# Two batches at a time in the routed attention of a four-layer kernel

### What is the reference?

```python
DIM, H, DH, NQ, NKV = 128, 8, 64, 64, 128
def heavy_attn(xq, ctx, scores_kv, gamma, Wq, Wkv, Wout, null_kv):
    xq, ctx = _rms(xq, gamma), _rms(ctx, gamma)
    q = (xq @ Wq.T)            # 64 routed queries, 8 heads of 64
    k, v = split(ctx @ Wkv.T)  # 128 routed keys and values
    k = concatenate([nk, k])   # one null key and value per head in front
    v = concatenate([nv, v * scores_kv])
    attn = softmax(einsum('bhid,bhjd->bhij', q, k) * SCALE)
    return einsum('bhij,bhjd->bhid', attn, v) @ Wout.T
...
heavy = heavy_attn(x[br, iq], x[br, ikv], skv, gamma, Wq, Wkv, Wout_h, null_kv)
out = broadcast_to(null_q, (b, n, d))   # tokens without a query get null_q
out = out.at[br, iq].set(heavy * sq)
return out + light
```

### What does the change do?

The heavy stage works on two batches (a pair, m, with its halves h) in one turn. The query projection takes the tokens of both batches in one matmul, and so does the key projection. The queries are no longer laid out with zeros: the scores are taken as tiles of 64 rows and 64 columns, two heads to a PSUM bank. The output projection takes both batches' 128 queries as its columns of weights. The null values go through the output weights once at the start (nvw), and are added by two small matmuls into the output instead of four into the values. The query row of null_q in the scatter goes: null_q is added to x by GpSimd, and taken off the heavy result by VectorE, so that the scatter contracts over 64 rows, one batch in the upper and one in the lower half. The scale of the scores moves into the eviction of the queries, and the negation into the maximum. PSUM holds one bank for the gather (GB), two for contents, output and scatter (XB), two for keys and the first half's scores (KB), two for the second half's scores and the transposes (TB), and one for queries and values (QB); none of them is double-buffered. The output projection of a pair now follows its values in the same turn. The normalisation of the probabilities stays one VectorE multiplication per batch.

Of the diff, cut to its core, the removed lines are left out where they can be read in the kernel above.

```diff
-    c["count"] = np.arange(P, dtype=f).reshape(P, 1)
+    c["count"] = (np.arange(P) % NQ).astype(f).reshape(P, 1)
...
+        M = B // 2
+        GC = NQ + NKV
+        qt = sb("qt", [P, HP, 2, NQ])
+        ot = sb("ot", [P, HP, 2, NQ])
+        hv = sb("hv", [P, E])
+        W_ = ctx.enter_context(nc.psum_tensor(tag + "h_ps", [P, 8, BANK], F32))
+        GB, XB, KB, TB, QB = 0, 1, 3, 5, 7
...
+            def null_rows():
+                for cc in range(2):
+                    for c in (cc, cc + 2):
+                        mm = nc.tensor.matmul(W_[0:HP, QB, cc * E:(cc + 1) * E], K["null_v"][:, HP * c:HP * (c + 1)],
+                                              K["wout_h"][:, c * E:(c + 1) * E], start=c < 2, stop=c >= 2)
+                mm.then_inc(p_w, 1)
+            def gather(m):
+                wait(pe, a_x, m)
+                wait(pe, v_p, m - 1)
+                for h in range(2):
+                    pe.wait_ge(s_y, 2 * m + h + 1)
+                    pe.wait_ge(s_g, 2 * m + h + 1)
+                    at = W_[:, GB, h * GW:(h + 1) * GW]
+                    for j in range(NT):
+                        nc.tensor.matmul(at, yl[:, h, j, :], g[:, h, j, :], start=(j == 0), stop=False)
+                        mm = nc.tensor.matmul(at, yh[:, h, j, :], g[:, h, j, :], start=False, stop=(j == NT - 1))
+                    mm.then_inc(p_g, 1)
+            def queries(m):
+                pe.wait_ge(a_x, m + 1)
+                if m == 0:
+                    pe.wait_ge(v_w, 1)
+                wait(pe, a_ot, m - 1)
+                for c in range(HP):
+                    mm = nc.tensor.matmul(W_[:, QB, c * P:(c + 1) * P], K["wq_h"][:, c * P:(c + 1) * P],
+                                          gx[:, :, 0:NQ], start=True, stop=True)
+                mm.then_inc(p_q, 1)
+            def keys(m):
+                wait(pe, a_e, 2 * m - 1)
+                for c in range(HP):
+                    mm = nc.tensor.matmul(W_[:, KB + c // 2, c % 2 * 2 * NKV:(c % 2 + 1) * 2 * NKV],
+                                          K["wk_h"][:, c * P:(c + 1) * P], gx[:, :, NQ:], start=True, stop=True)
+                    if c % 2:
+                        mm.then_inc(p_k, 1)
+            def contents(m):
+                wait(pe, v_x, m - 1)
+                for h in range(2):
+                    nc.tensor.matmul(W_[:, XB + h, :], gx[:, h, NQ:], K["wv_h"][:], start=True,
+                                     stop=True).then_inc(p_v, 1)
+            def scores(m):
+                if m == 0:
+                    pe.wait_ge(s_iv, 1)
+                pe.wait_ge(a_q, m + 1)
+                pe.wait_ge(a_k, 2 * m + 2)
+                for h in range(2):
+                    if h:
+                        wait(pe, a_p, 2 * m)
+                    for c2 in range(2):
+                        for e in range(2):
+                            for cc in range(2):
+                                r, c = slice(64 * e, 64 * e + 64), 2 * c2 + cc
+                                mm = nc.tensor.matmul(W_[64 * cc:64 * cc + 64, (KB, TB)[h] + e, c2 * K1:(c2 + 1) * K1],
+                                                      qt[r, c, h, :], kt[r, c, h, :], start=True, stop=True)
+                    mm.then_inc(p_r, 1)
+            def turn(m):
+                wait(pe, v_p, m)
+                pe.wait_ge(a_e, 2 * m + 2)
+                for h in range(2):
+                    pe.wait_ge(s_nm, 2 * m + h + 1)
+                    nc.tensor.transpose(W_[0:HP, GB, h * P:(h + 1) * P], pr[:, h, :, NKV], K["ident"][:])
+                    for s in range(HP):
+                        mm = nc.tensor.transpose(W_[:, TB + h, s * P:(s + 1) * P], pr[:, h, s, 0:NKV], K["ident"][:])
+                    mm.then_inc(p_n, 1)
+            def values(m):
+                pe.wait_ge(a_v, 2 * m + 2)
+                if m + 1 < M:
+                    pe.wait_ge(a_q, m + 2)
+                for h in range(2):
+                    pe.wait_ge(a_p, 2 * m + h + 1)
+                    for c in range(HP):
+                        for e in range(2):
+                            at = h * HP * NQ + c * NQ
+                            mm = nc.tensor.matmul(W_[64 * e:64 * e + 64, QB, at:at + NQ], vv[:, m % 2, h, 2 * c + e, :],
+                                                  pt[:, h, 2 * e + c // 2, c % 2, :], start=True, stop=True)
+                mm.then_inc(p_o, 1)
+            def output(m):
+                pe.wait_ge(a_ot, m + 1)
+                pe.wait_ge(v_p, m + 1)
+                pe.wait_ge(a_v, min(2 * m + 3, B))
+                for c in range(HP):
+                    nc.tensor.matmul(W_[:, XB, 0:E], ot[:, c].rearrange("p h q -> p (h q)"),
+                                     K["wout_h"][:, c * E:(c + 1) * E], start=(c == 0), stop=False)
+                for cc in range(2):
+                    mm = nc.tensor.matmul(W_[:, XB, 0:E], pz[:, cc].rearrange("p h q -> p (h q)"), nvw[:, cc, :],
+                                          start=False, stop=cc == 1)
+                mm.then_inc(p_h, 1)
+            def scatter(m):
+                pe.wait_ge(v_h, m + 1)
+                pe.wait_ge(v_t, m + 1)
+                pe.wait_ge(a_v, min(2 * m + 4, B))
                 for j in range(NT):
+                    for h in range(2):
+                        r = slice(64 * h, 64 * h + 64)
+                        mm = nc.tensor.matmul(W_[:, XB + h, j * P:(j + 1) * P], gt[r, j * P:(j + 1) * P], hv[r, :],
+                                              start=True, stop=True)
                 mm.then_inc(p_x, 1)
...
+            null_rows()
+            for n in range(M + 2):
+                if n < M:
+                    gather(n)
                 if n >= 2:
+                    scatter(n - 2)
+                if n < M:
+                    queries(n)
+                    keys(n)
+                if 1 <= n <= M:
+                    turn(n - 1)
+                if n < M:
+                    contents(n)
+                if 1 <= n <= M:
+                    values(n - 1)
+                if n < M:
+                    scores(n)
+                if 1 <= n <= M:
+                    output(n - 1)
...
+            def tokens(m):
+                act.wait_ge(p_g, 2 * m + 2)
+                wait(act, p_v, 2 * m)
+                nc.scalar.activation(gx[:], W_[:, GB, :].rearrange("p (h c) -> p h c", h=2)[:, :, 0:GC], ACT.Copy,
                                      scale=K["gam_h"][:, 0:1]).then_inc(a_x, 1)
...
+            def queries(m):
+                act.wait_ge(p_q, m + 1)
+                wait(act, p_r, 2 * m)
+                nc.scalar.activation(qt[:].rearrange("p c h q -> p (c h q)"), W_[:, QB, :], ACT.Copy,
+                                     scale=SCALE).then_inc(a_q, 1)
...
+            def exps(m, h, slots):
+                if slots[0] == 0:
+                    act.wait_ge(v_m, 2 * m + h + 1)
+                    wait(act, p_n, 2 * (m - 1) + h + 1)
+                for s in slots:
+                    ins = nc.scalar.activation(pr[:, h, s, :], W_[:, (KB, TB)[h] + s // 2, s % 2 * K1:(s % 2 + 1) * K1],
+                                               ACT.Exp, bias=nb[:, h, s:s + 1], accum_out=sums[:, h, s:s + 1])
+                if slots[-1] == HP - 1:
+                    ins.then_inc(a_e, 1)
...
+            for n in range(M + 1):
                 if n >= 1:
+                    exps(n - 1, 0, (0, 1, 2, 3))
+                    exps(n - 1, 1, (0, 1))
+                if n < M:
+                    tokens(n)
+                if n >= 1:
+                    exps(n - 1, 1, (2, 3))
+                if n < M:
+                    queries(n)
+                    keys(n)
+                if n >= 1:
+                    turned(n - 1)
+                if n < M:
+                    contents(n)
+                if n >= 1:
+                    values(n - 1)
...
+            def null_query(m):
+                xp = K["x"][:, pair(m), :]
+                nc.gpsimd.tensor_tensor(xp, xp, K["null_q"][:].unsqueeze(1).broadcast_to([P, 2 * NT, P]),
+                                        ALU.add).then_inc(s_nx, 1)
+            scaled(0)
+            scaled(1)
+            for n in range(M + 1):
+                if n + 1 < M:
+                    scaled(2 * n + 2)
+                    scaled(2 * n + 3)
+                if n >= 1:
+                    null_query(n - 1)
...
+            def maxima(m, h):
+                dve.wait_ge(p_r, 2 * m + h + 1)
+                at = (KB, TB)[h]
+                nc.vector.tensor_reduce(nb[:, h].rearrange("p (a k) -> p a k", a=2),
+                                        W_[:, at:at + 2, 0:2 * K1].rearrange("p a (k c) -> p a k c", k=2),
+                                        AX, ALU.max, negate=True).then_inc(v_m, 1)
+            def normalise(m, h):
+                dve.wait_ge(a_e, 2 * m + h + 1)
+                nc.vector.reciprocal(rs[:, h], sums[:, h]).then_inc(v_r, 1)
+                dve.wait_ge(v_r, 2 * m + h + 1)
```

(187 more changed lines are left out.)

85 lines of the change are left out of this document (15 added, 70 removed).

### What did one profiled run look like?

One profiled execution on the slowest core, in us unless ns is written; L12 is line 12 of the kernel. 1 busy time (PEld: TensorE's weight loads), 2 busy tenths in 40 slices (PEclk: granted clock), 3 DMA queues, 4 the chain that ended last, 5 costly groups with the idle time before them and its releaser, 6 DMA issues. The chain is left out here.

```text
span 1931.9 us, 68342 instructions
## 1 busy us (share of the span) xinstructions
PE 1757.4 (91%) x27689; PEld 1358.6 (70%) x27689; DVE 1497.1 (77%) x3602; ACT 1449.9 (75%) x4168; POOL 678.5 (35%) x798
## 2 busy tenths in 40 slices
PE   3888988887999999999979987889999999997998
PEld 1444444444788888888867865578888888886786
DVE  8999999998576787778876766757777777887664
ACT  4999999995788888887735547678888888773554
POOL 1010000001344445454444317344554555445331
PEclk7999999998999999999989999999999999998999
DMA  6565555540001010101020000001001010102011
GB/s 182 143 153 149 149 144 145 140 104 6 19 14 24 14 25 14 25 14 25 14 55 4 2 1 1 1 13 24 20 19 25 14 24 14 24 18 54 23 34 34
DMA packets 78210, 91.95 MB, mean 48 GB/s; under 512 B 11517, under 2 KB 67682, under 8 KB 77378
## 3 DMA queue, kind: packets, MB, share of 16 engines
q1 hardware_dynamic: 76602, 87.15, 18.2%
q10 hardware_dynamic: 1296, 0.44, 0.1%
HBM read 39.67 MB, written 31.10 MB: 37 GB/s over the span
## 5 line engine op out<-in xcount | busy, mean ns | idle before, releaser
L1481 POOL TENSOR_TENSOR f1l_pn<-f1l_p,f1l_rs 128x512 f32<-128x512 f32 (+1 forms) x256 | 207.6, 832 | 265.4 <-DVE f1l_rs L1185 264.2
L1481 POOL TENSOR_TENSOR f2l_pn<-f2l_p,f2l_rs 128x512 f32<-128x512 f32 (+1 forms) x256 | 207.6, 832 | 252.7 <-DVE f2l_rs L1185 252.6
L1065 ACT ACTIVATE f2l_p<-f2l_sm,f2l_nb 128x192 f32<-128x192 f32 x512 | 214.0, 443 | 44.3 <-DVE f2l_nb L1178 44.3
L1065 ACT ACTIVATE f1l_p<-f1l_sm,f1l_nb 128x192 f32<-128x192 f32 x512 | 213.7, 441 | 42.9 <-DVE f1l_nb L1178 42.9
L412 PE MATMUL r_acc<-r_pr,r_vp 128*32 128x128 f32 (+2 forms) x3584 | 193.7, 333 | 5.7 <-DVE r_pr L625 4.6
L522 ACT ACTIVATE r_pr<-r_far 128x1536 f32<-128x1536 f32 x128 | 194.6, 1521 | 4.2 <-PE r_far L396 4.0
L617 DVE SCALAR_TENSOR_TENSOR r_pr<-r_pr,k_lo,r_cap 128x512 f32<-128x512 f32 x256 | 180.4, 744 | 7.6 <-ACT r_pr L522 7.3
L625 DVE TENSOR_SCALAR r_pr<-r_pr,k_hi,k_lo 128x768 f32<-128x768 f32 x256 | 163.0, 677 | 0.0
L522 ACT ACTIVATE r_pr<-r_near 128x1024 f32<-128x1024 f32 x128 | 138.9, 1085 | 2.2 <-PE r_near L383 2.1
L1178 DVE TENSOR_REDUCE f2l_nb<-f2l_sm 128x4 f32<-128x768 f32 x128 | 115.9, 947 | 7.6 <-PE f2l_sm L885 7.5
L1178 DVE TENSOR_REDUCE f1l_nb<-f1l_sm 128x4 f32<-128x768 f32 x128 | 116.0, 947 | 6.7 <-PE f1l_sm L885 6.5
(11 more groups left out here) (500 smaller groups left out, 5334.2 us busy)
## 6 DMA issues: line engine op xcount, KB each, us to landing
rbf_rows<-r_part SPq DMA_DIRECT2D x112, 128.0 KB, 2.3
r_qs<-rbf_rows SPq DMA_DIRECT2D x60, 192.0 KB
r_ks<-rbf_rows SPq DMA_DIRECT2D x60, 192.0 KB
f1l_vs<-f1l_vv SPq DMA_DIRECT2D x64, 128.0 KB, 2.4
f2l_vs<-f2l_vv SPq DMA_DIRECT2D x64, 128.0 KB, 2.5
rbf_rows<-r_part SPq DMA_DIRECT2D x16, 384.0 KB, 3.1
rbf_rows<-r_part SPq DMA_DIRECT2D x16, 256.0 KB, 3.2
out<-k_x SPq DMA_DIRECT2D x16, 256.0 KB, 2.3
```

The source lines that it names most:

```text
L1065: ins = nc.scalar.activation(p[:, u % 2, k, :], sm[:, u % 2, k // 2, k % 2 * PW:(k % 2 + 1) * PW], ACT.Exp, bias=nb[:, u % 2, k:k + 1], ac ...
L1481: ins = nc.gpsimd.tensor_tensor(pn[:, u % 2, at:at + HU * w].rearrange("p (k c) -> p k c", k=HU), p[:, u % 2, :, cols], r.broadcast_to([P, ...
```

### What were the times without the change?

| what | value |
|---|---|
| time, median of 3 runs | 1935.32 us (1933.26 to 1937.63) |
| the profiled execution's own time | 1933.7 us |
| its span | 1931.9 us |
| mean granted TensorE clock | 0.975 of full speed |
| busy over the span: PE, DVE, ACT, POOL | 1757.4, 1497.1, 1449.9, 678.5 us |
| busy from 1050 to 1100 us (inside f1h): PE, DVE, ACT, POOL | 49.81, 35.32, 27.26, 19.49 us |
| busy from 1850 to 1900 us (inside f2h): PE, DVE, ACT, POOL | 49.81, 34.35, 26.04, 17.50 us |
| granted clock in both of these windows | 1.00 |

### What did the forecast say?

TensorE was taken to bound the second heavy stage (34 us saved) and VectorE to pace the first (25 us saved), together 59 us: 1876 us, 8 in 10 between 1858 and 1902.

### Did it help?

New time over old: 0.9687, so faster.

With the pair-wise heavy stage the kernel takes 1873.76 us (median of 4 runs, 1872.23 to 1878.35) against 1934.74 us before (median of 4 runs, 1933.26 to 1937.63). The ratio is 0.9687, with a 95% interval of 0.9665 to 0.9709: faster by 61 us, 3.1%.

What follows compares the result with a forecast made beforehand.

Steps and rivals of the forecast that it cites:

- TensorE bounds both stages, and what leaves it counts in full: Both heavy stages: TensorE bounds them at 17.25 us per pair; work taken off counts fully until another engine limits.
- Each item of the sum: 5.0 us off, 12.2 us per pair: TensorE per pair: queries 1.3, output 1.1, scatter 0.9, scores 0.9, null values 0.7, keys 0.2 us saved.
- VectorE sets the pace of the first stage, 13.3 us per pair: First heavy stage: VectorE's 9.6 us, statistics about 2.5 and a wait of about 1.2 make some 13.3 us per pair.
- Filling and draining cost 6 us per stage: Each heavy stage: filling and draining the pipeline of pairs takes about 6 us off the saving.
- ScalarE 8 us, GpSimd near 9 us: Heavy stages: ScalarE at about 8 us does not set the pace; GpSimd, with an added addition, stays near 9.
- The sum: 34 + 25 = 59 us, 1876 us: Second stage saves 8 times 5 less about 6, 34 us; first 8 times 3.9 less 6, 25 us; kernel 1876 us.
- The way to a slower kernel: Single-buffered banks open TensorE gaps, its clock drops: 18.3 us per pair, 1952 us; slower by over 0.2%: 0.04.

### Why the forecast time held, and which of its steps did not

The main cause of the 61 us is work taken off TensorE, which was busy for 49.81 us of 50 in both heavy stages before and for 50.00 of 50 after. Per pair of batches it went from 17.25 to 12.66 us. The largest savings per pair, from the two chains of waits, are the output projection with the null values (3.3 to 1.73 us), the queries (2.2 to 1.09), the scores (1.78 to 1.04) and the scatter (1.78 to 1.09). That TensorE time is what counts was shown from both sides: 8 passes (TensorE instructions) added to the output projection lengthened the pair by 0.90 us, both heavy stages (133.7 and 131.2 us instead of 126.4 and 125.2) and the kernel by 15.7 us; leaving out VectorE's one-hots of the keys, which took up to 9.7 us of its work in 50 away, left the pair at 12.66 us and the kernel within its uncertainty (1871.68 us).

- **TensorE bounds both stages, and what leaves it counts in full.** Held. With the query projection alone put back to one batch at a time the kernel took 1885.89 us, 12.1 us more, and the pair 13.56 us instead of 12.66.
- **Each item of the sum: 5.0 us off, 12.2 us per pair.** The mechanism held; the size did not quite: 4.6 us left, and a pair took 12.66. Measured: queries 1.09 (forecast 0.95), output with the null values 1.73 (1.40), scatter 1.09 (0.90), scores 1.04 for the pair (0.90), keys 1.73 (1.70). These are 0.8 us short; two items for which nothing was forecast gave 0.35 us back: the values 1.08 (two times 0.61 before) and the gather 2.09 (two times 1.15). The scatter's 0.90 took it that neighbours in different halves of the rows overlap: with the upper half's four matmuls ahead of the lower half's instead of alternating it took 1.64 us and the kernel 1880.71 us, 7.0 us more (the alternation also alternates the PSUM bank, and the two were not told apart). The estimates counted passes at 0.112 us or a fraction of it and left out about 0.2 us that a group costs once when its predecessor has another tile shape. In the profile before, that is visible: the queries took 1.11 us after the narrower output projection, but the keys with as many passes, right behind them, 0.95.
- **VectorE sets the pace of the first stage, 13.3 us per pair.** This step failed. The pair took 12.69 us there as in the second stage, TensorE was busy throughout, and less VectorE work bought nothing. VectorE's work was 43.46 us in 50, that is 11.0 us per pair and not 12.1, and it waited 1.5 us per pair for the exponentials and the output projection: it was near the limit, but not over it. The normalisation took 0.70 us and not the 1.19 us taken from the profile before, where it began while GpSimd was subtracting (0.63 us into an instruction of 1.27 us). After, the first of a pair came while GpSimd was idle, and the second began 0.17 us before GpSimd's next scaling (1079.92 against 1080.09 us). The one-hots took 4.1 us per pair and not 3.
- **Filling and draining cost 6 us per stage.** 8 times 17.25 - 12.66 is 36.7 us. The first stage gave 30.4, so it cost 6.3 us there; the second gave 34.8, so 1.9. In the first stage's drain the trace has TensorE idle for 2.1 us ahead of the last output projection, until VectorE's copy of the nulls, queued behind the statistics, was done, and the last scatter ran at the lower clock (2.08 us instead of 1.16).
- **ScalarE 8 us, GpSimd near 9 us.** Measured 8.2 and 9.5 to 9.8 us per pair.
- **The sum: 34 + 25 = 59 us, 1876 us.** The heavy stages gave 65.2 us in the profiled execution. The other stages took 6.5 us more in it, which they also did in executions of other kernels. The closeness of 1876 to 1873.76 us is in part luck, as several misses cancelled: the first stage gave 5.4 us more than forecast, since VectorE did not set its pace; in the second TensorE's items fell 3.3 us short and the drain was 4.1 us cheaper; and the spread of the rest took about as much back.
- **The way to a slower kernel** (single-buffered banks open gaps, and the clock drops) did not come: the granted clock was 1.00 in both windows. It fell towards 0.50 only between the stages and while they fill and drain, as it did before too, but for longer: while the first stage filled it was 0.50 from 1005 to 1020 us, where before it was 0.50 and 0.54 up to 1015 us and 1.00 from there.

That the normalisation stays on VectorE is not a cause: with that multiplication on GpSimd the kernel took 1874.57 us. Whether pairing also helps by giving the other engines a longer turn is open. When the null values' matmuls were left out of the batch-wise kernel, it took 1924.46 us, 10.7 us less where 18.6 was expected. The batch lost 0.53 of the 0.58 us removed, TensorE was still busy for 49.56 us of 50, and the chain of waits ran over ScalarE's turn of exponentials and tokens (2.21 us) beside TensorE's gather and output projection. That the pair-wise order hides this turn is read from the traces, whose chain after is TensorE alone; how much of the 61 us a batch-wise kernel with all the passes removed would keep was not tried.

### What carries over to other kernels?

When TensorE is busy without a gap, count its passes: sixteen passes of 64 columns took 1.93 us and eight of 128 with the same weights 1.09. This ends at 128 columns here: the keys' passes of 256 columns took 0.22 us each, so doing both batches in one pass took the keys only from 1.90 to 1.73 us. Products of 64 rows cost less when neighbours alternate between the halves of the rows, and of the PSUM banks with them (1.09 us against 1.64 for 16). Before forecasting that a second engine takes over the pace, use durations of its instructions beside the neighbour they will really have, and count its waits apart from its work: VectorE was 87% busy here, and taking work off it gained nothing. Count a fixed cost for every group whose tile shape differs from the one before.

### What did the hardware show?

A group of matmuls whose shape differs from its predecessor's takes about 0.2 us more than its passes. In the chain after, the first gather piece behind the 4-row null product takes 0.32 us and the others 0.11 to 0.12; 8 passes of the output projection take 1.09 us behind the 64x64 scores, while the second eight in the kernel that issues them twice add 0.89; keys (8 passes of 256 columns) and contents (4 of 512), with the same tile shape as their predecessor, take 1.73 and 1.72 us, no more than 16 times the 0.11 us of a transpose of 128 columns, so with nothing on top. The null column's transposes (128 rows, 4 columns) are an exception, 0.11 us. The Trainium skill, page "TensorEngine Tiling (Array Packing)", section "Key Properties", says that changing the tiling mode drains TensorE; the trace agrees in where the 0.2 us appear, except at that one. No run here changed the order of the shapes alone, so that the change of shape is the cause is not shown.

GpSimd's new addition can hold up VectorE. The comparison that makes the scatter's one-hots took 0.45 us in the first stage and 2.58 us in most turns of the second. Timeline of the kernel after, first the second stage and then the first:

```profile
1801.24 2.69 POOL L1825 TENSOR_TENSOR k_x<-k_x,k_null_q 128x1024 f32<-128x1024 f32 x1
1801.63 2.58 DVE L1853 TENSOR_SCALAR f2h_gt<-f2h_rows,k_count 128x512 f32<-128x512 f32 x1
```

```profile
1070.99 2.70 POOL L1825 TENSOR_TENSOR k_x<-k_x,k_null_q 128x1024 f32<-128x1024 f32 x1
...
1073.62 0.45 DVE L1853 TENSOR_SCALAR f1h_gt<-f1h_rows,k_count 128x512 f32<-128x512 f32 x1
```

In the second stage it begins 0.39 us into GpSimd's addition and ends 0.28 us after it (1804.21 against 1803.93). In the first the statistics stand in between and it comes as the addition ends, while the eight statistics instructions beside the addition took 1.63 us as a whole, not slowed (1.64 us later in that stage, at 1117.95 us, with GpSimd idle). The Trainium skill, page "SBUF — State Buffer", section "Who interferes with whom", says that VectorE in a two-port mode and GpSimd exclude each other for a whole instruction; the trace agrees in that the comparison ends only after the addition, though it does not show the mode. It costs nothing here, as TensorE sets the pace: the second stage's period is 12.66 us with it.

Where TensorE had little to do between two stages the granted clock fell to its lower level (1.2 GHz): it was 0.56 of full speed on average from 1122 to 1127 us of the kernel after and 0.50 from 1127 to 1142.5. TensorE had been busy for 7.13 us of the 10 before, with 2.14 us of idle time in one piece at 1119 us, and was busy for 0.44 us of the 5.5 after 1127; from 1137.5 to 1142.5 it was busy throughout, still at 0.50, and the clock was 0.94 in the five after. The last scatter of the first stage lies in the first of these stretches. In the timeline its 16 passes take 2.08 us, against 1.16 in the turn before:

```profile
1114.69 1.16 PE L1714 MATMUL f1h_ps<-f1h_hv,f1h_gt 64*128 64x128 f32 x16 [0.38 <-DVE f1h_hv L1878]
...
1123.31 2.08 PE L1714 MATMUL f1h_ps<-f1h_hv,f1h_gt 64*128 64x128 f32 x16 [0.38 <-DVE f1h_hv L1878]
```
